# Top-32 attention in a decoder on eight cores: GpSimd's two masks per unit as a comparison and a multiplication by one

## The chip, the cores and the metric

The program is a decoder of four layers (twelve blocks) on one Trainium2 chip, on all 8 NeuronCores. Cores 0 to 3 work on batch 0 and cores 4 to 7 on batch 1. The time is the device time of the slowest core in microseconds (us). No core waits for another inside the stage that the change touches: each computes it on its own.

Engines are named as the profile names them: PE is TensorE (PEld its weight loads), DVE is VectorE, ACT is ScalarE, POOL is GpSimd and SP is SyncE.

## What is computed

The stage that changes is the self-attention of layer 1. Of the scores of each query only the 32 largest take part in the softmax:

```python
scores = jnp.einsum('bhqd,bhkd->bhqk', q, k) / math.sqrt(D)
scores = scores + pos_bias
topk_vals, _ = jax.lax.top_k(scores, SPARSE_TOPK)        # SPARSE_TOPK = 32
thresh = topk_vals[..., -1:]
scores = jnp.where(scores >= thresh, scores, -jnp.inf)
weights = jax.nn.softmax(scores, axis=-1)
gated = weights * head_gates[None, :, None, None]
attn_out = jnp.einsum('bhqk,bhkd->bhqd', gated, v)
```

There are 16 heads, 512 queries and 512 keys per batch, all in float32.

## The kernel before

`top_attention` (L659) works in units. A unit is one head and one tile of 128 queries against all 512 keys, so there are 4 groups of heads x 4 query tiles x 4 heads = 64 units (L668), and each engine goes through them in its own fixed order, written out as Python loops. All waits are on semaphores, one `Signal` for each event.

VectorE's `max` gives the 8 largest values of each row at once. So the 32 largest take four passes (`first`, `second`, `third`, `fourth`, L796 to L820), and between the passes what was found has to be pushed out of the running. For the first two this is done by three engines together:

- DVE finds the 8 largest of unit u in `s_sb`, the copy of the scores in SBUF (`first`, L801).
- POOL compares the same row of `s_sb` with the 8th largest and writes a mask of ones and zeros in bf16, `first_mask` (`mask_first`, L876).
- PE multiplies this mask by a large negative diagonal and adds it onto the scores in their PSUM bank (`bar_first`, L712).
- DVE takes the next 8 from the bank (`second`, L807); POOL compares with the 16th largest (`mask_second`, L885); PE bars those too (`bar_second`, L718); DVE takes the third 8 (`third`, L813) and replaces them itself (L814), then the fourth 8 (`fourth`, L820).

After every fourth unit DVE works out, in six small instructions that begin at L827, the threshold of those four units (`smallest`). ACT copies each score bank to `s_sb` (L905), counts (L911), and makes the inputs of the softmax (L921, L924, L932). PE also places the bias and the scores of a new unit (L700, L706), turns the finished units (L728, L731) and multiplies by the values (L746).

At step i the engines do, in this order:

- DVE: `first(i)`, `second(i-1)`, `third(i-2)`, `fourth(i-3)`, and `smallest` when i-3 is the last of four units.
- POOL: `mask_first(i)`, `mask_second(i-1)`. So POOL's instructions alternate: first mask of unit i, second mask of unit i-1, first mask of unit i+1, and so on.
- PE: `bar_second(i-2)`, `place_bias(i+1)`, `scores(i+1)`, `values`, `bar_first(i)`, `turn(i-7)`.

The score banks are four (`NS`), so `place_bias(u)` waits until unit u-4 has been counted. The masks have two buffers each; `mask_first(u)` waits for the scores in SBUF, for `first(u)` and for `bar_first(u-2)`, and `mask_second(u)` for `second(u)` and `bar_second(u-2)`.

Elsewhere POOL normalises rows of the softmax with a tensor times a column times an immediate of one (L571 and L1087), scales and rounds (L2274), multiplies and takes a maximum (L2276), multiplies twice (L2278), scales rows after a mean was taken off (L136), and makes the additive masks at the start of the program (L2491 to L2499):

```python
nc.gpsimd.tensor_scalar(e, e, rden[:, u:u + 1], 1.0, ALU.mult, ALU.mult)                       # L571, L1087
nc.gpsimd.tensor_scalar(key_add[:], key_add[:], 0.0, 8.0 * NEG, ALU.is_equal, ALU.mult)        # L2491
link(pool, nc.gpsimd.tensor_scalar(mneg, mneg, 0.0, -1.0, ALU.is_equal, ALU.mult))             # L2497
nc.gpsimd.tensor_scalar(mneg, mneg, low, None, ALU.mult)                                       # L2499
return eng.tensor_scalar(core.xn[:, t, :], src[:, t, :], core.mv[:, t, 0:1], core.rstd[:, t:t + 1],
                         ALU.subtract, ALU.mult)                                               # L136
```

Of the kernel before, what the change touches and what calls it, by code (L numbers as in the profile page):

```python
# [13 lines left out]
ALU = mybir.AluOpType  # L14
# [644 lines left out]
def top_attention(core, ctx, q, k, v, bias, dst, ident, flip, barred, need, wo, bo, v_bias, prefetch=None):  # L659
# [7 lines left out]
    nc, sig = core.nc, core.sig  # L667
    units = [(g, qt, j) for g in range(H // 4) for qt in range(TB) for j in range(4)]  # L668
    U, BATCH, NB = len(units), 4, len(units) // 4
    NS, NW, NL, NET = 4, 10, 12, 8  # L670
    LATE = 7

    def sb(name, shape, dt=F32):
        return ctx.enter_context(nc.sbuf_tensor(f"{name}_{nc.next_id()}", shape, dt))

    s_sb, work, e_t = sb("t_s", [P, NW, T]), sb("t_work", [P, 2, T]), sb("t_et", [P, NET, TB, P])
    first_mask, second_mask, low_mask = (sb(n, [P, 2, T], BF16) for n in ("t_first", "t_second", "t_low"))
    unread = sb("t_unread", [P, T], BF16)
    best, least = sb("t_best", [P, NL, 32]), sb("t_least", [P, NL])
# [7 lines left out]
    with nc.Block() as block:  # L687
        if prefetch is not None:
            @block.sync
            def _(sp):  # L690
                prefetch(sp)
# [176 lines left out]
        @block.gpsimd  # L868
        def _(pool):
            def mask_first(u):  # L870

                pool.wait_ge(sig["s_taken"].sem, sig["s_taken"].at(u + 1))
                pool.wait_ge(sig["first_done"].sem, sig["first_done"].at(u + 1))
                if u >= 2:
                    pool.wait_ge(sig["first_barred"].sem, sig["first_barred"].at(u - 1))
                nc.gpsimd.tensor_scalar(first_mask[:, u % 2, :], s_sb[:, u % NW, :], best[:, u % NL, 7:8], None,  # L876
                                        ALU.is_ge).then_inc(
                    sig["first_masked"].sem, sig["first_masked"].step())

            def mask_second(u):  # L880

                pool.wait_ge(sig["second_done"].sem, sig["second_done"].at(u + 1))
                if u >= 2:
                    pool.wait_ge(sig["second_barred"].sem, sig["second_barred"].at(u - 1))
                nc.gpsimd.tensor_scalar(second_mask[:, u % 2, :], s_sb[:, u % NW, :], best[:, u % NL, 15:16], None,  # L885
                                        ALU.is_ge).then_inc(
                    sig["second_masked"].sem, sig["second_masked"].step())

            for i in range(U + 1):
                if i < U:  # L890
                    mask_first(i)
                if i >= 1:
                    mask_second(i - 1)
                if i == 0:
                    nc.gpsimd.memset(v[:].rearrange("p c (h w) -> p c h w", w=32)[:, :, :, 8], 1.0).then_inc(
                        sig["aux_pool"].sem, sig["aux_pool"].step())
# [2068 lines left out]
```

## Time and profile before

| what | us |
|---|---|
| median of 3 runs (lowest, highest) | 1171.45 (1161.41, 1212.61) |
| the profiled execution, its own time | 1177.91 |
| its span on the slowest core (core 4) | 1176.1 |
| spans of the eight cores | 1151.6 to 1176.1 |
| POOL busy, share of the span | 471.2, 40% |

The profile is of core 4. The top-32 stage lies at about 184 to 450 us of its span; the 64 first masks begin between 185.5 and 412.7 us. A busy time counts an engine's instructions alone, and an instruction's recorded length can overlap the next one's start by some hundredths of a microsecond.

### The profile page before, as it was taken

To read this page: it belongs to the slowest core of one execution; us is meant where nothing else is said; L and a number is where in the kernel's file an instruction comes from. 1 tells how busy PE (TensorE), PEld (TensorE's weight loads), DVE (VectorE), ACT (ScalarE), POOL (GpSimd) and SP (SyncE) were. 2 spreads that over 40 slices of the span, in tenths; PEclk is the share of its full clock that TensorE was granted. 3 is DMA by queue.
4 is the path that set the end of the run, shared out by engine and by line. 5 is a ranking of instruction groups with operands and counts; after the bars stand their busy time and mean duration, and the time that the engine had idled before them with its cause. 6 is when DMAs were issued, how large, how long until landed. Compare 5 with 4: busy or idle time off the path is not lost. (4 is left out here: it accounts for less than half of the span.)

```text
span 1176.1 us, 15501 instructions; the slowest of 8 cores (1151.6 to 1176.1 us)
## 1 busy us (share of the span) xinstructions
PE 1006.3 (86%) x4961; PEld 551.9 (47%) x4961; DVE 673.5 (57%) x1805; ACT 603.0 (51%) x1278; POOL 471.2 (40%) x469
## 2 busy tenths in 40 slices
PE   6997687888888857889979999988999999898755
PEld 2554352444444434546634445565444445564634
DVE  4674566999999933831266444572653332753445
ACT  3684223788888850443215777134075664152331
POOL 5121005888888812610036444341542332620401
PEclk9599797899999956899989999999887888899665
DMA  2400704000000001600010000020400000004000
GB/s 80 125 1 15 237 0 143 1 1 1 1 1 1 1 1 33 200 1 1 1 53 1 1 1 1 1 72 1 125 1 1 1 1 1 1 1 143 1 1 3
DMA packets 8290, 36.91 MB, mean 31 GB/s; under 512 B 913, under 2 KB 1425, under 8 KB 6802
## 3 DMA queue, kind: packets, MB, share of 16 engines
q1 hardware_dynamic: 8210, 35.93, 10.2%
q8 instruction: 40, 0.66, 0.2%
q14 instruction: 40, 0.33, 0.1%
HBM read 35.86 MB, written 0.07 MB: 31 GB/s over the span
## 5 line engine op out<-in xcount | busy, mean ns | idle before, releaser
L1097 DVE CUSTOM_DVE_ANT_0 w_e<-bank,key_add 128x512 f32<-128x512 f32 x128 | 86.9, 682 | 133.2 <-PE bank L1006 133.1
L1087 POOL TENSOR_SCALAR w_e<-w_e,xn 128x512 f32<-128x512 f32 x128 | 87.5, 695 | 141.4 <-DVE xn L1105 141.1
L195 POOL TENSOR_TENSOR rstd<-spread,minus_half 128x4 f32<-128x4 f32 (+1 forms) x18 | 17.5, 974 | 311.8 <-DVE spread L164 220.6
L876 POOL TENSOR_SCALAR t_first<-t_s,t_best 128x512 bf16<-128x512 f32 x64 | 100.1, 1563 | 50.9 <-PE bank L718 23.6
L885 POOL TENSOR_SCALAR t_second<-t_s,t_best 128x512 bf16<-128x512 f32 x64 | 100.1, 1565 | 0.0
L1133 ACT ACTIVATE w_et<-bank 128x512 f32<-128x512 f32 x128 | 70.3, 594 | 53.4 <-PE bank L1015 53.4
L1123 ACT ACTIVATE w_e<-w_e,xn 128x512 f32<-128x512 f32 x128 | 90.8, 715 | 1.5 <-DVE xn L1097 1.5
L1015 PEld LDWEIGHTS bank<-const_sb,w_e 128*128 128x128 f32 x512 | 59.6, 148 | 53.9 <-issue 29.4
L211 PE MATMUL bank<-const_sb 128*128 128x512 f32 x96 | 58.7, 759 | 30.3 <-DMA const_sb<-in_constants 7.6
L1006 PE MATMUL bank<-arena 64*128 64x512 f32 x256 | 79.2, 701 | 2.9 <-PEq L261 1.9
L1015 PE MATMUL bank<-const_sb,w_e 128*128 128x128 f32 x512 | 75.9, 296 | 0.5 <-ACT w_et L1133 0.4
L700 PE MATMUL bank<-arena,const_sb 128*128 128x512 f32 x128 | 71.2, 640 | 3.1 <-PEq L388 2.9
L310 POOL TENSOR_TENSOR arena<-rope_part,rope_swapped 128x512 f32<-128x512 f32 x48 | 62.2, 1320 | 22.9 <-DVE rope_swapped L333 22.3
L1027 PE MATMUL bank<-w_et,v 128*64 128x512 f32 x224 | 66.1, 671 | 0.0
L231 ACT ACTIVATE xn_t<-bank 128x256 f32<-128x256 f32 (+1 forms) x11 | 4.0, 365 | 101.1 <-PE bank L216 101.1
L295 ACT ACTIVATE v<-bank 128x512 f32<-128x512 f32 (+1 forms) x20 | 11.9, 596 | 83.4 <-PE bank L282 83.4
L1746 PE MATMUL bank<-xn_t,arena 128*128 128x512 f32 (+1 forms) x98 | 49.5, 628 | 3.6 <-ACT hid L1813 1.9
L1761 PEld LDWEIGHTS bank<-arena,hid 128*128 128x128 f32 (+1 forms) x392 | 46.6, 192 | 12.4 <-issue 5.7
L1761 PE MATMUL bank<-arena,hid 128*128 128x128 f32 (+1 forms) x392 | 48.8, 278 | 3.2 <-DVE hid L1860 1.8
L728 PE MATMUL bank<-const_sb,t_s 128*128 128x128 f32 x256 | 42.9, 295 | 8.7 <-ACT t_low L921 7.1
L801 DVE MAX8 t_best<-t_s 128x8 f32<-128x512 f32 x64 | 43.6, 681 | 11.3 <-ACT t_s L905 11.0
L905 ACT ACTIVATE t_s<-bank 128x512 f32<-128x512 f32 x64 | 37.7, 588 | 23.8 <-PE bank L706 23.8
(394 smaller groups left out, 2273.5 us busy)
## 6 DMA issues: line engine op xcount, KB each, us to landing
arena<-in_ffn SPq DMA_DIRECT2D x8, 1024.0 KB, 10.5
arena<-in_relative SPq DMA_DIRECT2D x16, 448.0 KB, 10.8
arena<-in_cross SPq DMA_DIRECT2D x8, 896.0 KB, 12.5
arena<-in_self SPq DMA_DIRECT2D x8, 512.0 KB, 8.2
small_sb<-in_early SPq DMA_DIRECT2D x1, 1945.5 KB, 14.1
arena<-in_ffn SPq DMA_DIRECT2D x4, 409.0 KB, 6.6
small_sb<-in_late SPq DMA_DIRECT2D x1, 1504.5 KB, 7.6
arena<-in_first SPq DMA_DIRECT2D x1, 1030.0 KB, 9.6
```

Source lines behind the costliest of these rows:

```text
L310: nc.gpsimd.tensor_tensor(dst, rope[2][:, n % RING, :nd], rope[3][:, n % RING, :nd], ALU.add).then_inc(sig["rope_done"].sem, sig["rope_don ...
L700: nc.tensor.matmul(s_bank[u % NS][:], flip, bias(4 * g + j, qt), start=True, stop=False)
L876: nc.gpsimd.tensor_scalar(first_mask[:, u % 2, :], s_sb[:, u % NW, :], best[:, u % NL, 7:8], None, ALU.is_ge).then_inc(sig["first_masked"] ...
L885: nc.gpsimd.tensor_scalar(second_mask[:, u % 2, :], s_sb[:, u % NW, :], best[:, u % NL, 15:16], None, ALU.is_ge).then_inc(sig["second_mask ...
L1006: nc.tensor.matmul(s_bank[(u + h) % NS][:], q[rows(h), p, qt * P:(qt + 1) * P], k[rows(h), p, :], start=True, stop=True).then_inc(sig["s_d ...
L1015: ins = nc.tensor.transpose(t_bank[u % NT2][:, c * P:(c + 1) * P], e_sb[:, u % NE, c * P:(c + 1) * P], ident)
L1027: ins = nc.tensor.matmul(o_bank[rows(h), :], v[:, c, at:at + 64], e_t[:, (2 * p + h) % NTS, c, :], start=c == 0, stop=c == TB - 1)
L1087: nc.gpsimd.tensor_scalar(e, e, rden[:, u:u + 1], 1.0, ALU.mult, ALU.mult).then_inc(sig["norm_rows"].sem, sig["norm_rows"].step())
L1097: nc.vector.tensor_tensor_reduce(out=e_sb[:, u % NE, :], in0=s_bank[u % NS][:], in1=key_add, scale=-scale, scalar=3.0e38, op0=ALU.add, op1 ...
L1123: nc.scalar.activation(e, e, ACT.Exp, bias=least[:, u:u + 1], scale=-1.0, accum_out=den[:, u:u + 1]).then_inc(sig["exp_done"].sem, sig["ex ...
L1133: nc.scalar.activation(e_t[:, (2 * p + h) % NTS, :, qt * P:(qt + 1) * P], t_bank[u % NT2][:].rearrange("p (k q) -> p k q", q=P), ACT.Copy) ...
L1761: ins = nc.tensor.matmul(out, hid[:m, r % 2, c, t * P:(t + 1) * P], down(c), start=c == 0, stop=c == nch - 1 and row is None)
```

## The change

Both masks of `top_attention` get a second operation. The first stays the comparison with a column of `best`; the second multiplies its result, a one or a zero, by the immediate 1.0, so the masks hold the same values. The waits, the tiles, the order of instructions on every engine and their number stay as they are: PE, DVE, ACT, POOL and SP each have the same rows in the same places.

```diff
@@ mask_first(u)
-                nc.gpsimd.tensor_scalar(first_mask[:, u % 2, :], s_sb[:, u % NW, :], best[:, u % NL, 7:8], None,
-                                        ALU.is_ge).then_inc(
+                nc.gpsimd.tensor_scalar(first_mask[:, u % 2, :], s_sb[:, u % NW, :], best[:, u % NL, 7:8], 1.0,
+                                        ALU.is_ge, ALU.mult).then_inc(
                     sig["first_masked"].sem, sig["first_masked"].step())
@@ mask_second(u)
-                nc.gpsimd.tensor_scalar(second_mask[:, u % 2, :], s_sb[:, u % NW, :], best[:, u % NL, 15:16], None,
-                                        ALU.is_ge).then_inc(
+                nc.gpsimd.tensor_scalar(second_mask[:, u % 2, :], s_sb[:, u % NW, :], best[:, u % NL, 15:16], 1.0,
+                                        ALU.is_ge, ALU.mult).then_inc(
                     sig["second_masked"].sem, sig["second_masked"].step())
```

## Rows read from the trace of the kernel before

**Rows 1.** Busy time by stretch: the masks' stage, and 20 us inside it.

```profile
core 4: us, PE busy (x) PEld busy (x) DVE busy (x) ACT busy (x) POOL busy (x), PEclk, DMA share, GB/s
185.00:420.00 235.00, 197.03 (x1233) 97.07 (x1231) 219.80 (x476) 188.69 (x368) 198.81 (x129) 0.94 0.05 17
240.00:260.00 20.00, 16.61 (x119) 8.49 (x119) 19.66 (x43) 17.23 (x34) 17.94 (x12) 1.00 0.00 1
```

**Rows 2.** One line of the kernel: lengths in ns (least/median/greatest), first and last start.

```profile
L876 POOL TENSOR_SCALAR t_first<-t_s,t_best x64: 1562/1563/1580, 185.5 to 412.7; 128x512 bf16<-128x512 f32 x64
...
L885 POOL TENSOR_SCALAR t_second<-t_s,t_best x64: 1563/1564/1567, 189.7 to 415.8; 128x512 bf16<-128x512 f32 x64
```

**Rows 3.** Timeline of DVE over the end of a group of four units.

```profile
307.32 0.70 DVE L813 MAX8 t_best<-bank 128x8 f32<-128x512 f32 x1
...
309.33 0.15 DVE L827 TENSOR_SCALAR t_whole<-t_count 128x4 f32<-128x4 f32 x1
...
310.55 0.68 DVE L801 MAX8 t_best<-t_s 128x8 f32<-128x512 f32 x1
...
323.41 0.15 DVE L827 TENSOR_SCALAR t_whole<-t_count 128x4 f32<-128x4 f32 x1
```

**Rows 4.** Timeline of POOL over the same stretch.

```profile
305.27 1.56 POOL L885 TENSOR_SCALAR t_second<-t_s,t_best 128x512 bf16<-128x512 f32 x1
306.92 1.56 POOL L876 TENSOR_SCALAR t_first<-t_s,t_best 128x512 bf16<-128x512 f32 x1
308.45 1.56 POOL L885 TENSOR_SCALAR t_second<-t_s,t_best 128x512 bf16<-128x512 f32 x1
311.39 1.56 POOL L876 TENSOR_SCALAR t_first<-t_s,t_best 128x512 bf16<-128x512 f32 x1 [1.37 <-PE bank L718]
```

**Rows 5.** Timeline of PE: the barring that follows the second mask of 305.27.

```profile
306.89 0.39 PE L718 MATMUL bank<-t_second,barred 128*128 128x512 bf16 x1 [0.24 <-POOL t_second L885]
```

**Rows 6.** Groups of POOL by line: two operations, the first a multiplication.

```profile
L1087 POOL TENSOR_SCALAR w_e<-w_e,xn 128x512 f32<-128x512 f32 x128 | 87.5, 695 | 141.4 <-DVE xn L1105 141.1
L571 POOL TENSOR_SCALAR e_sb<-e_sb,xn 128x256 f32<-128x256 f32 x16 | 7.8, 487 | 9.4 <-DVE xn L589 9.4
L2274 POOL TENSOR_SCALAR bhid<-bhid,scale 128x512 f32<-128x512 f32 x4 | 2.8, 696 | 0.4
L2276 POOL TENSOR_SCALAR step<-size,rstd 128x1 f32<-128x1 f32 x4 | 1.2, 294 | 0.4
L2278 POOL TENSOR_SCALAR step<-step,wmean 128x1 f32<-128x1 f32 x4 | 1.1, 267 | 0.4
```

**Rows 7.** The same view: comparison with multiplication, one operation, two columns.

```profile
L2491 POOL TENSOR_SCALAR key_add<-key_add 128x512 f32<-128x512 f32 x1 | 1.9, 1942 | 0.1
L2499 POOL TENSOR_SCALAR mask_sb<-mask_sb 128x308 f32<-128x308 f32 x2 | 2.0, 984 | 0.2
L136 POOL TENSOR_SCALAR xn<-x_sb,mv,rstd 128x128 f32<-128x128 f32 x9 | 7.8, 867 | 1.0
```

**Rows 8.** L2497 by itself: least/median/greatest ns of its two.

```profile
L2497 POOL TENSOR_SCALAR mask_sb<-mask_sb x2: 1242/1407/1572, 17.5 to 22.5; 128x308 f32<-128x308 f32 x2
```

**Rows 9.** Timeline where PE's clock fell inside the stage, and POOL beside it.

```profile
371.54 0.50 PE L718 MATMUL bank<-t_second,barred 128*128 128x512 bf16 x1 [0.49 <-POOL t_second L885]
371.56 1.56 POOL L876 TENSOR_SCALAR t_first<-t_s,t_best 128x512 bf16<-128x512 f32 x1
371.82 1.91 PE L700 MATMUL bank<-arena,const_sb 128*128 128x512 f32 x2
...
375.97 1.56 POOL L876 TENSOR_SCALAR t_first<-t_s,t_best 128x512 bf16<-128x512 f32 x1 [1.32 <-ACT t_s L905]
```

**Rows 10.** Busy time by stretch, just behind the last masks; columns as in the first group.

```profile
420.00:426.00 6.00, 3.46 (x24) 2.63 (x24) 3.13 (x11) 3.51 (x7) 0.00 (x0) 0.50 0.00 0
```

**Rows 11.** Timeline of DVE at the end of the masks.

```profile
416.25 0.70 DVE L813 MAX8 t_best<-bank 128x8 f32<-128x512 f32 x1 [0.57 <-PE bank L718]
...
419.40 0.70 DVE L813 MAX8 t_best<-bank 128x8 f32<-128x512 f32 x1 [1.05 <-PE bank L718]
```

## The prediction

> **What bounds the kernel now.** I read the busy time by stretch first. The masks' stage takes 235 us, and in it DVE is busy for 219.8 us, POOL for 198.8 and PE for 197.0 [rows 1]. In an undisturbed 20 us of it DVE is busy for 19.66 us: DVE sets the pace there, and POOL, with 17.94 us, is the next to fill up. Then POOL's two lines: 64 first masks and 64 second masks of 1.563 and 1.564 us each [rows 2], so 3.13 us for a unit. The starts of the first masks run from 185.5 to 412.7 us: 63 intervals in 227.2 us, or 3.606 us for a unit [rows 2]. POOL has a slack of 0.48 us per unit, on average.
>
> The timeline shows where that slack lies. DVE's threshold work begins at 309.33 and, four units later, at 323.41 us [rows 3]: an undisturbed group of four units takes 14.08 us, 3.52 per unit. Inside it POOL goes without a gap in three units (starts 1.53 to 1.65 us apart) and stands still once for 1.37 us [rows 4]. The view names PE's L718 as what ended that wait, but PE's L718 had run long before, at 306.89 us [rows 5]. What really came last is DVE's `first`: it started at 310.55 us, behind the threshold work of 309.33 [rows 3], and POOL's first mask came at 311.39, when that `first` was through.
>
> This gives the loop on which I rest the sum. The second mask of 305.27 ends at 306.83; PE bars it at 306.89 [rows 5]; DVE's `third` starts at 307.32, then come the replacement, the fourth pass, the threshold work and `first`, and POOL's next-but-one first mask starts at 311.39 [rows 3, 4]. From the end of that second mask to this start it is 4.56 us. Between the two POOL has a first and a second mask of its own to do (306.92 and 308.45). Without the threshold work, 1.22 us (309.33 to 310.55), the loop takes 3.34 us.
>
> **The change part by part.** Only the duration of 128 POOL instructions changes; nothing is moved, added or waited for anew. So everything hangs on what the two-operation form of a comparison costs, which the trace of before doesn't show with these operands. What it shows around it:
>
> - Two operations are fast where the first is a multiplication: 695 ns with times column, times one, and 696 with times column, plus number, over 512 elements; 487 over 256 [rows 6].
> - A comparison followed by a multiplication is slow: 1942 ns over 512 elements [rows 7], with two immediates in place of a column and an immediate.
> - One operation alone takes 984 ns over 308 elements [rows 7], the comparison with multiplication over the same 308 takes 1242 ns where it is least disturbed [rows 8]. The second operation there adds 258 ns, which over 512 elements is 429.
> - Over one element, where only the fixed cost is left, times and times takes 267 ns, but times and maximum 294, with a column and an immediate in both [rows 6]. So the operations, and not only the kinds of operand, decide which way an instruction is carried out. That is thin evidence, but it says that the fast way is for certain pairs of operations.
>
> I take the comparison's pair to be outside the fast way. Its length by the direct row is 1.942 us; by the other road 1.564 + 0.429 = 1.993 us. I take 1.967, the middle, as both are near. The bounds beyond these: downwards the fast 0.695 us; upwards the row with two columns, a subtraction and a multiplication, 867 ns over 128 elements [rows 7]. With a fixed part of 267 ns that is 600 for 128 elements, so 2400 for 512, 2.67 us in all.
>
> Now the pace. Two masks take 2 x 1.967 = 3.93 us. That is more than the 3.34 us of the loop without threshold work and more than DVE's 3.52 a unit, so POOL sets the pace in three units of four. In the fourth the loop of 4.56 us is the longer one, and POOL still stands idle for 4.56 - 3.93 = 0.63 us: DVE no longer runs ahead, its `third` starts only when the second mask is barred, so the threshold work falls into POOL's way once per group. A group becomes 3 x 3.93 + 4.56 = 16.35 us, 4.09 per unit. Over 63 intervals: 63 x 4.09 = 257.5 us against 227.2, so +30.3 us. The 227.2 hold some 5 us beyond the undisturbed pace (63 x 3.52 = 221.8), from other waits; I let POOL's slower pace cover them. Behind the last first mask stand two more second masks, 0.4 us longer each, of which DVE waits for both already [rows 11]: +0.8. Sum: +31 us.
>
> What was hidden has no cover left. POOL's added 0.40 us per mask, 0.81 per unit, first uses up its slack of 0.48; the rest, 0.33, is on the path, with 0.63 / 4 = 0.16 for the standstill: 0.49, as 4.09 less 3.606 says. Against the profiled execution's own 1177.91 us this makes 1209; that execution lay 6.5 above the median of the runs shown, and on that median of 1171.45 it makes 1202, which is what I give. With 1.942 the group is 16.2 and the sum 28 + 0.8 = 29; with 1.993 it is 16.5 and 34. With the upper bound of 2.67 us POOL alone sets the pace, 5.34 a unit: 63 x 5.34 - 227.2 = +109. The length itself can be off, but nothing near says so: the one-column masks of today, 1564 ns for 512, lie close to the one-operation row with an immediate (984 x 512 / 308 = 1636 ns), so a column and a bf16 output add nothing large.
>
> **The rivals.**
>
> *The pair is fast, 0.70 us.* For it: rows 6 have just this shape, a column and then the immediate 1.0. Against it: the only comparisons with a multiplication are slow [rows 7, 8]. Price: two masks take 1.4 us and POOL is out of the way, but DVE stays: of its 235 us it stands idle for 15.2 in all [rows 1]. At the end it waits 0.57 + 1.05 us for barred scores [rows 11], at the start a few us, and each group can shrink by little more than a tenth. I take 6 us off: 1165. That is the other side: not slower. The point from which it decides is the length of a mask: below about 1.67 us (half of the loop's 3.34) POOL sets no pace in the plain units.
>
> The Trainium skill, GPSIMD Engine Reference, section 3.1, says that a loop body with up to two arithmetic operations per element is bound by the memory port at 1.03 cycles an element, and section 7 says that comparisons can reach the same rate. By that rule the second operation is free and the mask could come down to 512 x 1.03 / 1.2 GHz = 439 ns, an estimate from that page, beside the fixed part. The trace agrees for the multiplications (208 ns for 256 elements more, 0.81 ns each [rows 6]) and not for the comparisons (1942 ns [rows 7]). The sum by the rule would be this rival's, the sum by the rows is mine.
>
> *The second operation costs nothing on top, 1.56 us.* For it: a multiplication by one may be passed over. Against it: the 258 ns that the second operation adds in rows 7 and 8, there with minus one. Time: 1171, no change.
>
> *The standstill is hidden.* If DVE keeps enough of a lead that the threshold work doesn't reach POOL, the pace is 3.93 in every unit: 63 x 3.93 - 227.2 + 0.8 = +21, 1192. Against it: four score banks and two mask buffers leave DVE no room to run ahead, since its `third` needs the second mask itself.
>
> *PE's clock falls.* PE waits more with a slower POOL. The granted clock was 1.00 in the 20 us of rows 1 with PE busy for 16.6 of 20, and 0.50 (the 1.2 GHz level) just behind the masks with PE busy for 3.5 of 6 us [rows 10]. With my forecast PE's work of 16.6 x 3.52 / 20 = 2.9 us fills 71% of a unit, between the two. At the place where the clock fell inside the stage the bias matmuls took 1.91 us and POOL's next first mask came 4.41 us after the one before [rows 9]. Were all units like that, the sum would be 63 x 4.41 - 227.2 + 0.8 = +51: 1223.
>
> **How the numbers follow.** My forecast has 0.50; the fast pair 0.14; no added cost 0.14; the standstill hidden 0.12; the clock 0.10. A measurement of this kernel tells about 2% from no change, 23.4 us. My forecast's own range is 29 to 34 us, all above it, though by a margin of only 6 at its lower end; with 0.47 of its 0.50, the clock's 0.10 and 0.04 of the hidden standstill, slower has 0.61. The fast pair, the free second operation and the rest give 0.37 for within 2%; 0.02 is left for faster by over 2%, which the 15.2 us of DVE's idle time hardly allow (1.3%). The range goes down to 1164, so that it holds no change and most of the fast pair, and up to 1228, past the clock's 1223; left out are the upper bound of 2.67 us, a fast pair that gives more, and mishaps. The likeliest case's own range is 1198 to 1208.
>
> **What would show it.** In the profile after, L876 and L885 read 1.94 to 1.99 us each; POOL's busy time is 128 x 0.40 = 51 us higher; the first masks' starts lie 3.9 us apart in three units and some 4.5 in the fourth; L827 comes every 16.3 us; DVE now waits before L813 in most units, for PE's L718 and through it for POOL; PE and ACT have the same work as before, and everything ahead of 184 us and behind the stage is as long as it was. I am wrong in the price if L876 reads 0.7, 1.56 or over 2.1 us; wrong in the pace if the masks are 1.97 us long and L827 comes every 15.7 us or every 17 and more; and the clock's rival shows as L700 at 1.9 us in many units and a granted clock well under 1.00 from 230 to 400 us.

## The result, and the profile after

The changed kernel is slower. Its runs have a median of 1208.34 us (1200.86 to 1240.04, 4 runs) beside 1192.03 us (1161.41 to 1226.69, 4 runs) for the kernel before; the ratio of the times is 1.034 with a 95% interval of 1.019 to 1.049. Measured again it was 1.029 (1.018 to 1.041). The ratio is taken over the executions in the faster of two states of the chip (three of the four after, mean 1205.9 us, and two of the four before, mean 1166.4), while the medians hold the slower ones too. The forecast of 1202 us against 1171.45, a ratio of 1.026, lies in both intervals; that the loss is over 2% doesn't follow from either, since their lower ends are 1.9% and 1.8%. The medians differ by 16.3 us, the two means by 39.4, and the before-runs of the first measurement alone are 65 us apart, so the size of the loss is better read from the traces.

In the profiled execution (1211.35 us, of core 1, span 1209.6 us) the price of a mask and POOL's load come first. The lines of POOL's two masks:

```profile
L876 POOL TENSOR_SCALAR t_first<-t_s,t_best x64: 1990/1995/2004, 185.2 to 444.9; 128x512 bf16<-128x512 f32 x64
```

```profile
L885 POOL TENSOR_SCALAR t_second<-t_s,t_best x64: 1992/1995/1998, 189.8 to 448.8; 128x512 bf16<-128x512 f32 x64
```

A mask takes 1.995 us where it took 1.563 [rows 2], and the first masks run over 259.7 us where they ran over 227.2. That is +32.5 us. The span as a whole is longer by 1209.6 - 1176.1 = 33.5 us: the masks begin at the same place (185.2 and 185.5), and from the last first mask to the end it is 764.7 us now and 763.4 before. So the loss lies in this one stretch and just behind it: from the last first mask to the last threshold work it is 9.35 us before and 10.62 after, which is the other 1.3 us.

```profile
422.00 0.15 DVE L827 TENSOR_SCALAR t_whole<-t_count 128x4 f32<-128x4 f32 x1
```

```profile
455.49 0.15 DVE L827 TENSOR_SCALAR t_whole<-t_count 128x4 f32<-128x4 f32 x1
```

The first line is of the kernel before, the second of the changed one. Each trace comes from another core, but this doesn't make the difference: over all eight cores the same stretch is 226.1 to 233.0 us before (mean 228.9) and 259.2 to 262.0 after (mean 260.2), so +31.3 us in the mean. Behind the last first mask, by contrast, the cores of one execution differ by up to 29 us in both kernels (736.1 to 763.4 before, 736.2 to 765.3 after). The time of the slowest core carries that spread.

The busy time by stretch, for an undisturbed 20 us and for the whole stage (PE, PEld, DVE, ACT, POOL, then the granted clock), beside [rows 1]:

```profile
240.00:260.00 20.00, 14.79 (x106) 7.75 (x105) 16.89 (x36) 15.74 (x30) 19.38 (x11) 1.00 0.00 0
...
185.00:450.00 265.00, 201.32 (x1215) 99.33 (x1214) 220.74 (x471) 188.94 (x363) 252.31 (x129) 0.92 0.05 16
```

DVE and POOL have changed places. DVE was busy for 19.66 of 20 us and is for 16.89; POOL went from 17.94 to 19.38. DVE's work in the stage is still 220.7 us (219.8 before): it is the same work, with waits between.

The timeline shows the waits where the prediction put them. These are POOL's rows over the end of a group of four units, and the start of the first mask after it, to be laid beside [rows 4]:

```profile
306.00 2.00 POOL L885 TENSOR_SCALAR t_second<-t_s,t_best 128x512 bf16<-128x512 f32 x1
307.97 2.00 POOL L876 TENSOR_SCALAR t_first<-t_s,t_best 128x512 bf16<-128x512 f32 x1
309.94 2.00 POOL L885 TENSOR_SCALAR t_second<-t_s,t_best 128x512 bf16<-128x512 f32 x1
312.56 1.99 POOL L876 TENSOR_SCALAR t_first<-t_s,t_best 128x512 bf16<-128x512 f32 x1 [0.62 <-PE bank L718]
314.53 1.99 POOL L885 TENSOR_SCALAR t_second<-t_s,t_best 128x512 bf16<-128x512 f32 x1
316.51 1.99 POOL L876 TENSOR_SCALAR t_first<-t_s,t_best 128x512 bf16<-128x512 f32 x1
```

DVE over the same stretch, to be laid beside [rows 3]:

```profile
308.48 0.70 DVE L813 MAX8 t_best<-bank 128x8 f32<-128x512 f32 x1 [0.17 <-PE bank L718]
...
310.49 0.17 DVE L827 TENSOR_SCALAR t_whole<-t_count 128x4 f32<-128x4 f32 x1
310.69 0.19 DVE L828 TENSOR_TENSOR t_early<-const_sb,t_whole 128x32 f32<-128x32 f32 x1
...
311.72 0.68 DVE L801 MAX8 t_best<-t_s 128x8 f32<-128x512 f32 x1
...
317.06 0.70 DVE L813 MAX8 t_best<-bank 128x8 f32<-128x512 f32 x1 [0.87 <-PE bank L718]
```

POOL goes from mask to mask in 1.97 us (306.00, 307.97, 309.94), so 3.94 us for a unit, and stands still once, for 0.62 us, behind the threshold work of 310.49. The second mask of 306.00 ends at 308.00, DVE's third pass follows at 308.48, and the next-but-one first mask comes at 312.56: 4.56 us, the loop of before to the hundredth although the masks inside it are longer. In the other units DVE waits ahead of its third pass (0.87 us at 317.06) for scores that POOL's mask has to bar first. The starts of the first masks lie 3.94, 3.94, 3.95 and 4.59 us apart in nearly every group, together 16.42 us where an undisturbed group took 14.08 [rows 3].

### The profile page after: what moved, and what is told of

Its sections match the earlier page's. It is cut to its first block and busy times, and to the rows that moved or that the text cites. A ratio compares the mean times of both kernels' runs of the same rounds, so it can differ in the third digit from the quotient of the medians.

```text
span 1209.6 us, 15501 instructions; the slowest of 8 cores (1181.7 to 1209.6 us)
## 1 busy us (share of the span) xinstructions
PE 1012.0 (84%) x4961; PEld 556.5 (46%) x4961; DVE 677.2 (56%) x1805; ACT 605.7 (50%) x1278; POOL 524.0 (43%) x469
## 5 line engine op out<-in xcount | busy, mean ns | idle before, releaser
L876 POOL TENSOR_SCALAR t_first<-t_s,t_best 128x512 bf16<-128x512 f32 x64 | 127.7, 1995 | 30.4 <-DVE t_best L801 18.3
L885 POOL TENSOR_SCALAR t_second<-t_s,t_best 128x512 bf16<-128x512 f32 x64 | 127.7, 1995 | 0.0
L700 PE MATMUL bank<-arena,const_sb 128*128 128x512 f32 x128 | 73.9, 662 | 2.9 <-PEq L388 2.9
L718 PE MATMUL bank<-t_second,barred 128*128 128x512 bf16 x64 | 27.0, 422 | 49.3 <-POOL t_second L885 49.1
L813 DVE MAX8 t_best<-bank 128x8 f32<-128x512 f32 x64 | 44.4, 694 | 28.8 <-PE bank L718 28.6
L932 ACT ACTIVATE t_et<-bank 128x512 f32<-128x512 f32 x64 | 38.2, 597 | 28.7 <-PE bank L731 28.7
```

The lines of the kernel that those rows point to most:

```text
L700: nc.tensor.matmul(s_bank[u % NS][:], flip, bias(4 * g + j, qt), start=True, stop=False)
```

## The experiments

Where only the trace of a run is told, the kernel ran once or leaves work out, or its times can't size so small a difference.

**One mask alone.** The first of the unit, and in another kernel the second:

```diff
@@ mask_first, first_only (mask_second stays)
-  ..., best[:, u % NL, 7:8], None, ALU.is_ge)
+  ..., best[:, u % NL, 7:8], 1.0, ALU.is_ge, ALU.mult)
@@ mask_second, second_only (mask_first stays)
-  ..., best[:, u % NL, 15:16], None, ALU.is_ge)
+  ..., best[:, u % NL, 15:16], 1.0, ALU.is_ge, ALU.mult)
```

> Only the first mask of each unit gets the second operation. Theory (POOL sets the pace, with one standstill per group of four behind the threshold work): the first mask takes 1.99 us, the second 1.56, so a first and a second mask together 3.50 us from start to start; the group takes 3 x 3.50 + 4.59 = 15.1 us, and the 63 intervals between first masks 238 us (before 227, both masks 260): about a third of the whole loss, +11 us, 1.0%. Rival (every added microsecond of POOL's work counts alike): 0.43 of 0.86 us per unit, so half of the loss, 63 intervals in 243.5 us, +16 us, 1.4 to 1.7%.

> Only the second mask of each unit gets the second operation. Theory: the same as with the first alone, since the loop counts from the end of a second mask and holds one of each: 15.1 us per group, 238 us for the 63 intervals, +11 us. Rival: the second mask stands ahead of the third pass and the counting, so it costs more than the first: over 243 us here and under 236 with the first alone.

Measured: 1.015 (1.010 to 1.021) with the first and 1.012 (1.005 to 1.019) with the second. POOL's first masks in the timeline of the first of the two kernels:

```profile
269.74 2.00 POOL L876 TENSOR_SCALAR t_first<-t_s,t_best 128x512 bf16<-128x512 f32 x1 [1.05 <-PE bank L718]
...
273.26 2.00 POOL L876 TENSOR_SCALAR t_first<-t_s,t_best 128x512 bf16<-128x512 f32 x1
...
276.78 2.00 POOL L876 TENSOR_SCALAR t_first<-t_s,t_best 128x512 bf16<-128x512 f32 x1
...
280.29 2.00 POOL L876 TENSOR_SCALAR t_first<-t_s,t_best 128x512 bf16<-128x512 f32 x1
...
284.89 2.00 POOL L876 TENSOR_SCALAR t_first<-t_s,t_best 128x512 bf16<-128x512 f32 x1 [1.05 <-PE bank L718]
```

A group takes 15.15 us (269.74 to 284.89), 3.52 three times and then 4.6, and 15.13 with the second mask. The forecast was 15.1, and the fourth interval is the same 4.6 as with both masks: the loop through the threshold work doesn't grow with the masks' length, only the other three intervals do. That is the rule of the prediction's sum, seen at a second point. Which mask is longer makes no difference that the traces show, so the rival of the second run falls (it wanted over 243 us with the second mask and under 236 with the first).

But the 63 intervals took 244.1 and 242.1 us, not 238. In the mean of eight cores they took 243.9 and 243.2, so 15.0 and 14.3 us more than before: 48% and 46% of the whole loss, and not the third that I expected. The group alone gives 46% (1.07 of 2.34 us). This can't be told from the half that the rival of the first run wanted; its 243.5 us was the better number. The third came from a slip: I took 63 undisturbed intervals, 238 us, less the measured 227, which holds some 5 us of other waits. These waits are not all covered when POOL is only slightly slower: in the first of the two kernels three intervals of 4.55 to 4.80 us stand in the place of 3.52. In each of the three PE's clock had fallen. Here is one:

```profile
257.16 0.53 PE L718 MATMUL bank<-t_second,barred 128*128 128x512 bf16 x1 [0.49 <-POOL t_second L885]
257.48 1.91 PE L700 MATMUL bank<-arena,const_sb 128*128 128x512 f32 x2
259.32 0.79 PE L706 MATMUL bank<-k,q 32*128 32x512 f32 x1
...
261.74 1.02 PE L700 MATMUL bank<-arena,const_sb 128*128 128x512 f32 x2
```

The bias matmuls take 1.91 us in place of 1.02, and the first mask of 261.63 came 4.55 us after the one before, so 1.03 late. The other two have bias matmuls of 1.92 and 1.91 us at 226.15 and 349.81.

**The comparison second.** Does the first operation decide the price?

```diff
-  ..., s_sb[:, u % NW, :], best[:, u % NL, 7:8], None, ALU.is_ge)
+  ..., s_sb[:, u % NW, :], 1.0, best[:, u % NL, 7:8], ALU.mult, ALU.is_ge)
```

> Both masks as a multiplication by one first and the comparison with the column second; the masks' values are the same. Theory A (the fast way is for certain pairs, of which a comparison is none): 1.95 to 2.05 us per mask and the same time as the changed kernel, 1.03. Theory B (the first operation decides, and a multiplication is fast): 0.7 to 0.9 us per mask, POOL out of the way, the 63 intervals in 219 to 224 us, 0.5% faster than before.

Measured: 1.995 us per mask, groups of 16.4 to 16.5 us, ratio 1.022 (1.019 to 1.026), whose interval overlaps with the changed kernel's. Theory A holds. A multiplication ahead of the comparison doesn't help.

**The price that the fast rival wanted.** This kernel's masks are zeros, so it leaves out the barring, and with it the search for the 32 largest.

```diff
-  ..., best[:, u % NL, 7:8], None, ALU.is_ge)
+  ..., best[:, u % NL, 7:8], 0.0, ALU.mult, ALU.mult)
```

> Both masks as the scores times the column, times zero: masks of zeros, so nothing is barred and the top 32 are not found; the work of all engines otherwise stays. It prices the fast rival of the prediction. Theory: 0.70 us per mask also with a bf16 output, DVE sets the pace with 14.0 us per group, the 63 intervals take 219 to 224 us (before 227), the whole 3 to 8 us less than before, under 1%. Rival: bf16 output or the sharing of memory with DVE keeps it slow (over 1.2 us per mask); or DVE has hidden slack and the whole gains over 1.5%.

Measured: 0.69 us per mask with a bf16 output. Two starts of first masks, a unit apart, in its timeline:

```profile
273.11 0.69 POOL L876 TENSOR_SCALAR t_first<-t_s,t_best 128x512 bf16<-128x512 f32 x1 [1.82 <-PE bank L718]
...
276.30 0.69 POOL L876 TENSOR_SCALAR t_first<-t_s,t_best 128x512 bf16<-128x512 f32 x1 [1.82 <-PE bank L718]
```

POOL stands idle for 1.82 us before a first mask; the unit still takes 3.18 to 3.19 us and the group 13.95, 0.13 less than before. DVE sets the pace. The 63 intervals take 224.3 us, 2.9 less than before (224.7 in the mean of eight cores, 4.2 less): just outside the 219 to 224 that I expected. At three places, where a group of heads ends, two intervals are 4.7 to 4.8 and 3.85 us long, which before took 3.46 and 3.67. The times can't show so small a gain: the five runs go from 1160.64 to 1182.35 us, those of the kernel before beside them from 1165.9 to 1181.7. So even a mask at less than half of its price buys 3 to 4 us in the stage by the traces, about 0.3% of the program.

**Other pairs of operations, three kernels.** The masks are made in the kernel before. In the first two all are zeros, in the third the first one is, so the search for the 32 largest is again left out.

```diff
@@ prices_a: first mask, second mask
+  ..., 0.0, 0.0, ALU.mult, ALU.max)
+  ..., 0.0, 0.0, ALU.mult, ALU.mult)
@@ prices_b
+  ..., 0.0, None, ALU.mult)
+  ..., 0.0, 0.0, ALU.add, ALU.mult)
@@ prices_c
+  ..., best[:, u % NL, 7:8], 0.0, ALU.subtract, ALU.mult)
+  ..., best[:, u % NL, 15:16], 0.0, ALU.is_ge, ALU.add)
```

> Prices, in the kernel before: first mask times zero then maximum with zero, second mask times zero then times zero, all immediates; both masks are zeros, so nothing is barred. Theory (the fast way is for multiplication followed by multiplication or addition): first 1.9 to 2.0 us, second 0.70. Rival (any pair that begins with a multiplication is fast): 0.70 both.

> Prices, in the kernel before: first mask times zero alone, second mask plus zero then times zero; nothing is barred. Theory: one operation alone is never fast, 1.50 to 1.57 us for the first; the second is outside the pairs seen fast, 1.9 to 2.0. Rival (arithmetic pairs are all fast, only comparisons and maxima are not): 0.70 for the second.

> Prices, in the kernel before: first mask the scores less a column, then times zero (zeros, so the first mask bars nothing); second mask the comparison with the column, then plus zero, the same values as before. Theory (outside the fast way the second operation costs 0.43 us whatever it is): 1.95 to 2.0 us both. Rival: the addition behind the comparison is free, 1.56, or subtract and multiply is 2.6 as the row with two columns would have it at this width.

POOL's groups by line, of the three kernels in this order (busy us and mean ns of one stand behind the first bar):

```profile
L876 POOL TENSOR_SCALAR t_first<-t_s 128x512 bf16<-128x512 f32 x64 | 122.8, 1919 | 88.2 <-issue 48.6 <-DVE t_best L801 19.4 <-ACT t_s L905 9.3
L885 POOL TENSOR_SCALAR t_second<-t_s 128x512 bf16<-128x512 f32 x64 | 39.6, 618 | 0.7 <-DVE t_best L807 0.7
```

```profile
L876 POOL TENSOR_SCALAR t_first<-t_s 128x512 bf16<-128x512 f32 x64 | 95.2, 1488 | 115.2 <-issue 39.6 <-PE bank L718 38.2 <-DVE t_best L801 19.8
L885 POOL TENSOR_SCALAR t_second<-t_s 128x512 bf16<-128x512 f32 x64 | 39.5, 617 | 1.1 <-DVE t_best L807 1.1
```

```profile
L876 POOL TENSOR_SCALAR t_first<-t_s,t_best 128x512 bf16<-128x512 f32 x64 | 128.4, 2006 | 30.8 <-DVE t_best L801 18.4 <-PE bank L718 9.3 <-issue 3.0
L885 POOL TENSOR_SCALAR t_second<-t_s,t_best 128x512 bf16<-128x512 f32 x64 | 128.4, 2006 | 0.0
```

The same kinds of operand, two immediates, cost 618 ns with times and times and 1919 with times and maximum, in the same kernel. So it is the pair of operations that decides. Sum then product is fast as well (617), which my theory in prices_b had wrong. Difference then product isn't (2006), though it is arithmetic too. One operation alone, times zero, costs 1488. A comparison then a sum costs what a comparison then a product does. One more kernel, run once:

```diff
-  ..., best[:, u % NL, 7:8], None, ALU.is_ge)
+  ..., best[:, u % NL, 7:8], 0.0, ALU.subtract, ALU.is_ge)
```

> Both masks as the scores less the column, then compared with zero: the same masks. It prices another pair. Theory A (all pairs outside the fast way cost about the same): 1.95 to 2.05 us per mask, group 16.4 us. Rival (a subtraction is what makes L136 take 867 ns over 128 elements): 2.6 us or more per mask, POOL alone sets the pace at over 5.2 us per unit, the 63 intervals take over 320 us.

Measured: 1.995 us per mask, groups of 16.4 us, 63 intervals in 259.9 us. All pairs outside the fast way cost 1.92 to 2.01 us over 512 elements. The 867 ns of L136 over 128 elements [rows 7], from which my upper bound of 2.67 us came, is thus not the price of a subtraction. Its two columns as operands are one difference that is left, and that was not tried, so its cause stays open.

**The standstill.** Three kernels with the changed masks: the changed kernel once more, a control in which the softmax's work comes one step later, and that control with the threshold work moved.

```diff
@@ top_attention, late8 and moved
-    LATE = 7
+    LATE = 8
@@ block.vector, moved only
+                if 0 <= i - 4 < U and (i - 4) % BATCH == BATCH - 1:
+                    smallest((i - 4) // BATCH)
                 if 0 <= i - 2 < U:
                     third(i - 2)
                 if 0 <= i - 3 < U:
                     fourth(i - 3)
-                    if (i - 3) % BATCH == BATCH - 1:
-                        smallest((i - 3) // BATCH)
```

> The changed kernel once more, in the same call as the next three, to size the loss. By the stage in the traces (+32.5 us between the first and the last first mask) the ratio to before is 1.028; by the first measurement 1.034 with 1.019 to 1.049.

> The changed kernel with the softmax's work one step later (LATE 8 in place of 7), the control for the next. Nothing in POOL's loop depends on it: 16.4 us per group as in the changed kernel, and up to 4 us more at the stage's end for one more unit left over there.

> The changed kernel with LATE 8 and DVE's threshold work moved from behind the fourth pass to just ahead of the third pass of the next step, where DVE waits for POOL anyway. Theory (the standstill of 0.63 us per group is the threshold work in POOL's loop): the standstill goes, 3.94 us in every unit, 15.8 us per group, 63 intervals in 248 to 250 us, 10 us less than the control. Rival (the interval of 4.59 has another cause, such as ACT or the score banks): the group stays at 16.4 us, or ACT now waits for the threshold and the group gets longer.

Measured in the traces: the group takes 16.4 us in the changed kernel and in the control, and 16.23 with the threshold work moved; its long interval goes from 4.59 to 4.40 us, not to 3.94. The theory's 0.64 us came to 0.19, and the 63 intervals took 258.6 us, not 248 to 250. The control is not quite neutral either: its 63 intervals take 263.6 us where the changed kernel's take 259.7 (263.4 and 260.2 in the mean of eight cores), in part at the ends of a group of heads, where an interval of 5.1 us stands in place of 4.59. So the moved kernels are compared with the control. The ratios (1.029, 1.038 with 1.022 to 1.053, 1.038 with 1.020 to 1.056) can't tell the kernels apart. DVE's timeline with the work moved shows why:

```profile
303.51 0.28 DVE L827 TENSOR_SCALAR t_whole<-t_count 128x4 f32<-128x4 f32 x1
303.82 0.65 DVE L828 TENSOR_TENSOR t_early<-const_sb,t_whole 128x32 f32<-128x32 f32 x1
304.39 0.15 DVE L829 SCALAR_TENSOR_TENSOR t_rest<-t_whole,t_count 128x4 f32<-128x4 f32 x1
...
305.31 0.69 DVE L813 MAX8 t_best<-bank 128x8 f32<-128x512 f32 x1
```

And POOL's, at the same time:

```profile
301.77 2.00 POOL L885 TENSOR_SCALAR t_second<-t_s,t_best 128x512 bf16<-128x512 f32 x1
303.74 1.99 POOL L876 TENSOR_SCALAR t_first<-t_s,t_best 128x512 bf16<-128x512 f32 x1
```

L828 takes 0.65 us here, 0.19 in every other kernel so far. It starts 0.08 us after a mask of POOL's. The same kernel has both: where L828 starts 0.07 to 0.09 us after a mask has begun it takes 0.65 us, and at the few places where it starts 0.74 or 0.75 us into one it takes 0.19. The threshold work and `third` thus start 1.80 us apart (303.51 to 305.31) and not 1.22. The last kernel puts the work one pass earlier, ahead of `second(i-1)`, where it should miss POOL's start:

> The changed kernel with LATE 8 and the threshold work ahead of the second pass instead of ahead of the third, where two of its small instructions ran long: L828 took 0.65 us in 0.19's place, having started 0.08 us after one of POOL's masks. Theory (that extra 0.46 us is what kept 0.45 of the 0.64 us standstill): one pass earlier the threshold work starts 0.8 us before POOL's next mask, L828 is back at 0.19 us, and the long interval falls from 4.40 to 3.95 us, at most 4.1 if another two-input instruction (L834) now meets POOL's start: 15.8 to 15.9 us per group, 63 intervals in 249 to 254 us. Rival (the standstill has another cause): the long interval stays at 4.4 to 4.6 us with L828 at 0.19.

POOL's first masks in its timeline, and DVE's threshold work:

```profile
296.01 1.99 POOL L876 TENSOR_SCALAR t_first<-t_s,t_best 128x512 bf16<-128x512 f32 x1
...
299.96 2.00 POOL L876 TENSOR_SCALAR t_first<-t_s,t_best 128x512 bf16<-128x512 f32 x1
...
303.90 2.04 POOL L876 TENSOR_SCALAR t_first<-t_s,t_best 128x512 bf16<-128x512 f32 x1
...
307.90 1.99 POOL L876 TENSOR_SCALAR t_first<-t_s,t_best 128x512 bf16<-128x512 f32 x1
```

```profile
303.07 0.15 DVE L827 TENSOR_SCALAR t_whole<-t_count 128x4 f32<-128x4 f32 x1
303.25 0.19 DVE L828 TENSOR_TENSOR t_early<-const_sb,t_whole 128x32 f32<-128x32 f32 x1
```

In this group, and in most, L828 is back at 0.19 us and the long interval is gone: the four are 3.94, 3.95, 3.94 and 4.00 us, the group 15.84. It isn't gone everywhere. In three groups a second small instruction with two inputs, L834, has just begun when a mask starts; it takes 0.89 us in place of 0.26, and the interval is 4.43 or 4.44 us, more than the 4.1 that I had allowed for:

```profile
271.73 0.89 DVE L834 SCALAR_TENSOR_TENSOR t_fit<-t_early,t_best 128x100 f32<-128x100 f32 x1
```

```profile
271.82 1.99 POOL L876 TENSOR_SCALAR t_first<-t_s,t_best 128x512 bf16<-128x512 f32 x1
```

At two ends of a group of heads L828 meets a mask's start again (0.65 us), and the interval there is 5.0 us, as in the control. The 63 intervals take 254.7 us, 8.9 less than the control's 263.6 and 5.0 less than the changed kernel's, and just above the 249 to 254 that I expected. The standstill is DVE's threshold work in POOL's loop, and it is 0.6 us of each group, as the sum had it. The whole is still at 1.029 (1.023 to 1.036) of the kernel before: the times can't tell this kernel from the control, and POOL's two masks of 3.94 us stay longer than DVE's 3.52 per unit. None of these versions beats the kernel before.

## Why the prediction came out as it did

**The step that failed: a loss of 31 us taken as clear of 2%.** The prediction says that a measurement of this kernel tells about 2% from no change (23.4 us), that its own range of 29 to 34 us lies all above it, and from this gives slower 0.61. The measured interval runs from 1.9% to 4.9%, 1.5% either way, and the second from 1.8% to 4.1%. So the kernel is slower, but that it is slower by over 2% is not shown. With an interval of this width it would have taken a ratio near 1.035, some 41 us (an estimate: 2% and 1.5% of 1171.45). The mechanism below was right; the terms that were mis-sized are the price of a mask, the waits that POOL's pace was to cover, and the end of the stage.

**The bound and the loop: right.** DVE set the pace and POOL's slack was used up first. The loop of 4.56 us and the 0.63 us standstill were measured as 4.56 and 0.62. That the standstill is DVE's `first` behind the threshold work, and not PE's L718 that the view names, is shown by moving that work in the changed kernel; for the kernel before it is read from the trace. The slack of before was not all in that one place: the next group's masks start up to 1.72 us apart (316.10 and 317.82), where back to back they start 1.53 apart.

**The price: 1.967 us forecast, 1.995 measured.** I had two roads, 1.942 from the direct row and 1.993 from the second operation's own cost over 308 elements, and took the middle, 1.967. It is 1.995: the second road was right. With 1.993 my sum was +34. That error was partly offset by another: I took a pair of masks as twice the recorded length, but masks start 1.97 us apart, 0.025 less than they last. So the pace, 3.94 in the plain units, was forecast as 3.93. That it came this near is luck: two errors that cancel.

**The covering of other waits: partly wrong.** I let POOL's slower pace cover the 5 us of other waits. In the profiled execution 1.1 us are left (259.7 less 63 x 16.42 / 4 = 258.6), and over the eight cores 0.6 to 3.4. What is covered are the waits at the ends of a group of heads: 3.46 and 3.67 us before, 3.95 and 3.94 after, the plain pace. What isn't are the places where PE's clock falls. At the one from 225 us on in this trace, at 316.81, the interval is 4.45 us. In the trace of the second measurement, of core 0, the stretch takes 262.9 us, 4.3 above 258.6, and 3.9 of these stand in six intervals beside such places.

**The end of the stage: 0.8 us forecast, 1.3 measured.** From the last first mask to the last threshold work it is 10.62 us and was 9.35. The two second masks there are 0.43 us longer each, which gives 0.9; the rest is open.

**The sum.** +31 us forecast, +32.5 in the stage and +33.5 in the span measured. The mean over the eight cores of the stage's loss is 31.3. The number of 1202 us lies 6 us below the 1208.34, and within the range; with before-runs from 1161 to 1227 us that nearness says little, and the agreement to trust is the one inside the stage.

**The fast pair (0.14).** Its price exists, for other operations: 0.69 us with a column and bf16. By the Trainium skill, GPSIMD Engine Reference, section 7, a loop body with a comparison can reach about 1.03 cycles an element when it is unrolled by two. The trace doesn't agree for this instruction: the comparison's pair takes 1995 ns over 512 elements and the multiplications' 692, and the measurement decides. My 6 us for this rival was more than the stretch gained, 2.9 us on the profiled cores and 4.2 in the mean of eight.

**No added cost (0.14), the hidden standstill (0.12).** The first falls with the 0.43 us. The second comes true only when the threshold work is moved, at 15.84 us per group against the 15.72 that I had for it.

**The clock (0.10).** Past the start it fell at single places only. In the first 30 us of the stage the granted clock was 0.73 before and 0.50, the 1.2 GHz level, after:

```profile
185.00:215.00 30.00, 23.08 (x48) 7.98 (x47) 23.07 (x47) 11.65 (x25) 24.78 (x17) 0.73 0.35 128
```

```profile
185.00:215.00 30.00, 24.77 (x35) 7.03 (x34) 20.45 (x42) 8.40 (x19) 27.25 (x15) 0.50 0.42 136
```

The first line is of the kernel before, the second of the changed one. The first seven intervals of the changed kernel still took 28.5 us, no more than seven at the plain 4.105. In the stretch from 225 us on, the matmuls of L700 took 1.91 or 1.92 us at one place in the trace of before [rows 9] and at one in that of after, and at four in the second measurement's, with two more at about 1.55. The interval beside such a place is some 0.5 to 0.7 us above 3.95, far from the +51 us of this rival; in the undisturbed stretch the granted clock stayed at 1.00 (the 2.4 GHz level) with PE busy for 14.79 of 20 us.

**The pairs.** That the operations decide rested on 27 ns between two one-element rows [rows 6]. The runs bear it out: 618 and 1919 ns with the same operands.

## What to carry to other kernels

Price a GpSimd form by its exact pair of operations before it is used: a second multiplication took a product over 512 elements from 1488 to 618 ns, and a comparison from 1563 to 1995. Ask how long the loop through the waits is, not only how much slack an engine has on average: POOL had 0.48 us of slack per unit, but a quarter of the units could not use a faster or slower POOL at all, and the others took the whole difference once it passed DVE's pace. Where an engine now has waits, work of another loop can be moved into them, if its small instructions don't meet the start of a GpSimd instruction, as they did here in two of the orders tried. And before a forecast of 3% is called clear of a 2% threshold, look how far apart the runs of the kernel before lie.

## What the runs showed of the hardware

A GpSimd `tensor_scalar` over 128x512 took 617 to 696 ns for times-times, plus-times and times-plus, 1488 for times alone, 1563 for a comparison alone, 1919 for times-maximum, and 1942 to 2006 ns for the pairs tried with a comparison or with a difference. So a second operation can make an instruction cheaper by more than half (1488 to 618) or dearer by more than a quarter (1563 to 1995).

A small DVE instruction with two inputs in SBUF (L828, 128x32) took 0.65 us in place of 0.19 when it started 0.08 us after a mask on GpSimd had begun, and 0.19 when it started 0.75 us into one (310.69 and 309.94 in the changed kernel's timeline). Two other small instructions with two inputs did alike: L834 took 0.89 us in place of 0.26 when a mask began 0.09 us into it, and L831 0.53 in place of 0.23 when it started 0.25 us into a mask, here in the last kernel:

```profile
223.52 0.53 DVE L831 TENSOR_TENSOR t_early<-t_rest,const_sb 128x68 f32<-128x68 f32 x1
```

```profile
223.27 2.00 POOL L876 TENSOR_SCALAR t_first<-t_s,t_best 128x512 bf16<-128x512 f32 x1 [0.55 <-issue]
```

If each was held up by what it took too long, all three came free some 0.54 us after the mask's start (0.08 + 0.46, 0.63 - 0.09, 0.25 + 0.30; an estimate from these rows). At other places of the same kernel L834 began 0.08 or 0.09 us ahead of a mask and kept its 0.26 to 0.29 us, and there the mask took 2.04 to 2.07 us in place of 1.99. The Trainium skill, SBUF - State Buffer, section "Who interferes with whom", says that a DVE instruction with two SBUF inputs and a GpSimd instruction that reads SBUF exclude each other, and that the later one waits until the other is through. The trace agrees that these two meet, and that now one and now the other is held up. It differs on how long: the mask went on for 1.9 us, and L828 was held up for 0.46 us, or for nothing when the mask was well on its way.
